# Loading a ranked table in six pieces, more PSUM banks for the queries, and zeros written by ScalarE

### Which function is being tuned?

```python
# L0: sum over edges of edge_weight * (x W + b)[src]   (index sorted the other way)
out = segment_sum(edge_weight[:, None] * hidden[src], dst)
# L1: messages with ReLU, summed by destination
node_messages = relu(concat(x[row], x[col], edge_dist) @ W_msg + b_msg)
aggr = segment_sum(node_messages, col)
new = x @ W_res + relu(concat(x, aggr) @ W_upd + b_upd)
# L2: attention with 4 heads of 32, softmax over the edges of a destination
scores = einsum('ehc,ehc->eh', q[col], k[row]) / sqrt(C)
out = segment_sum(v[row] * softmax_by_segment(scores), col) + x @ Wr + br
# L3: maximum over edges of a message with the weight of the edge's relation
msg = where(rel == r, x[src] @ weight[r] + bias[r])
h = x @ weight[-1] + bias[-1] + segment_max(msg, dst)
x = layernorm(x + layer(x))      # after each layer
```

### What was edited?

In `edges_sum1` the table is loaded in six pieces of 20, 16, 16, 16, 16 and 14 blocks, each with a semaphore. The first is issued after the loads of group 0 and the others one for each quad. TensorE waits for the first piece at group 0, for the second at group 1 and for the others ahead of the last quad of group 1. In `edges_sum1` and `edges_max3` the zeros of `acc` are written by ScalarE (ACT), as a copy of one column of zeros broadcast, where VectorE had a memset. In `edges_attend2` the batches of queries go round four PSUM tiles (the two of `q` and those of `red`) where they had two.

```diff
--- before.py
+++ after.py
@@ -997,7 +997,10 @@
         dist, w_dist, place_row = m.sb("dist", [1, 2, QE]), m.sb("w_dist", [1, D]), m.sb("place_row", [P, P])
         msg_ps, red_ps = ([m.ps(f"{x}{i}", [P, QE]) for i in range(2)] for x in ("msg", "red"))
         place_ps = m.ps("place", [P, QE])
-        consts_in, tab_in, cleared, place_made = m.sem("consts_in"), m.sem("tab_in"), m.sem("cleared"), m.sem("place_made")
+        consts_in, cleared, nil_made, place_made = m.sem("consts_in"), m.sem("cleared"), m.sem("nil_made"), m.sem("place_made")
+        PIECES = [(0, 20), (20, 36), (36, 52), (52, 68), (68, 84), (84, NB)]
+        tab_in = [m.sem(f"tab_in{i}") for i in range(len(PIECES))]
+        nil = m.sb("nil", [P, 1])
         edges_in, dist_in, hot_out = ([m.sem(f"{x}{h}") for h in range(2)] for x in ("edges_in", "dist_in", "hot_out"))
         spread_made, pre_made, msg_made, hot_made, red_made, copied, merged = (m.sem(x) for x in ("spread_made", "pre_made", "msg_made", "hot_made", "red_made", "copied", "merged"))
         block = ctx.enter_context(nc.Block())
@@ -1010,7 +1013,16 @@
                 if isinstance(n, int) and n == 0:
                     sp.dma_start(w_dist[:, :], a["w_dist"]).then_inc(consts_in, 16)
                     sp.dma_start(place_row[:, :], a["place_row"]).then_inc(consts_in, 16)
-                    sp.dma_start(tab[:, 0:NB, :], t["ranked1"][:, 0:D].rearrange("(b p) f -> p b f", p=P)).then_inc(tab_in, 16)
+
+            def load_tab(first):
+
+                def load_piece(n, h, k, j):
+                    i = first + QUADS * n + j if isinstance(n, int) else len(PIECES)
+                    if i < (len(PIECES) if first else 1):
+                        lo, hi = PIECES[i]
+                        sp.dma_start(tab[:, lo:hi, :], t["ranked1"][lo * P:hi * P, 0:D].rearrange("(b p) f -> p b f", p=P)).then_inc(tab_in[i], 16)
+
+                return load_piece
 
             def load(n, h, k):
                 if any_yet(QUADS * free(n)):
@@ -1037,7 +1049,7 @@
                 sp.nop(nofuse=True)
                 sp.dma_start(t["hot"][bass.ds(n, 1), :, j * QE:(j + 1) * QE].rearrange("o p e -> p (o e)"), hot[:, j % 2, :]).then_inc(hot_out[j % 2], 16)
 
-            pipelined(sp, [(at_group(load_ix), -4), (at_group(load), -2), (load_dist, -1), (store_hot, 0)])
+            pipelined(sp, [(at_group(load_ix), -4), (at_group(load), -2), (load_tab(0), -2), (load_dist, -1), (load_tab(1), 0), (store_hot, 0)])
             for h in range(2):
                 sp.wait_ge(hot_out[h], 16 * ((QUADS_IN_ALL + 1 - h) // 2))
 
@@ -1048,8 +1060,7 @@
         @block.tensor
         def _(pe):
             pe.wait_ge(consts_in, 16 * 2)
-            pe.wait_ge(tab_in, 16)
-            pe.wait_ge(cleared, 2)
+            pe.wait_ge(nil_made, 2)
             pe.matmul(place_ps[:, 0:P], keep.ident[:, :], place_row[:, :], start=True, stop=True)
             pe.matmul(place_ps[:, P:P + 2], keep.ident[:, :], keep.iota[:, :], start=True, stop=True).then_inc(place_made, 1)
 
@@ -1057,6 +1068,11 @@
                 q = QUADS * n + j
                 if j == 0:
                     pe.wait_ge(edges_in[h], landed(k, EDGE_DMAS))
+                    if isinstance(n, int) and n < 2:
+                        pe.wait_ge(tab_in[n], 16)
+                if j == QUADS - 1 and isinstance(n, int) and n == 1:
+                    for piece in tab_in[2:]:
+                        pe.wait_ge(piece, 16)
                 blocks = values_of_quad(nc, mybir.EngineType.PE, meta[0:1, h, 0:TILES], j, NB - 1)
                 ps = msg_ps[j % 2]
                 if any_yet(free(q)):
@@ -1087,7 +1103,9 @@
 
         @block.scalar
         def _(act):
-            act.wait_ge(cleared, 2)
+            act.wait_ge(nil_made, 2)
+            act.copy(acc[:, 0, :], nil[:, :].broadcast_to([P, WIDE])).then_inc(cleared, 1)
+            act.wait_ge(cleared, 1)
 
             def relu(n, h, k, j):
                 q = QUADS * n + j
@@ -1115,8 +1133,8 @@
 
         @block.vector
         def _(v):
-            v.memset(tab[:, NB, :], 0.0).then_inc(cleared, 1)
-            v.memset(acc[:, 0, :], 0.0).then_inc(cleared, 1)
+            v.memset(tab[:, NB, :], 0.0).then_inc(nil_made, 1)
+            v.memset(nil[:, :], 0.0).then_inc(nil_made, 1)
             v.wait_ge(place_made, 1)
 
             def spreads(n, h, k, j):
@@ -1154,6 +1172,7 @@
             m.sem(x) for x in ("turned_in", "run_made", "turned", "back_made", "hot_made", "red_made", "copied", "ix_made", "cleared", "run_cleared", "consts_in", "place_made"))
         edges_in, ix_of = ([m.sem(f"{x}{h}") for h in range(2)] for x in ("edges_in", "ix_of"))
         block = ctx.enter_context(nc.Block())
+        nil, nil_made = m.sb("nil", [P, 1]), m.sem("nil_made")
         EDGE_DMAS = 3
 
         @block.sync
@@ -1226,6 +1245,8 @@
 
         @block.scalar
         def _(act):
+            act.wait_ge(nil_made, 1)
+            act.copy(acc[:, 0, :], nil[:, :].broadcast_to([P, WIDE])).then_inc(cleared, 1)
             act.wait_ge(cleared, 1)
 
             def copy_back(n, h, k, j):
@@ -1309,6 +1330,7 @@
         turn_ps, ex_ps = m.ps("turn", [P, QE]), m.ps("ex", [P, QE])
         consts_in, cleared, nil_made, weights_in, own_q_made, tab_made = (m.sem(x) for x in ("consts_in", "cleared", "nil_made", "weights_in", "own_q_made", "tab_made"))
         BATCHES = -(-NB // QUAD)
+        query_ps = [q_ps[0], q_ps[1], red_ps[0], red_ps[1]]
 
         def batch_blocks(i):
 
@@ -1382,10 +1404,10 @@
 
             pe.wait_ge(weights_in, 16 * 2)
             for i in range(BATCHES):
-                if i >= 2:
-                    pe.wait_ge(tab_made, free(i))
+                if i >= len(query_ps):
+                    pe.wait_ge(tab_made, i - len(query_ps) + 1)
                 for c, b in enumerate(batch_blocks(i)):
-                    mm = pe.matmul(q_ps[i % 2][:, c * D:(c + 1) * D], tab[:, b, :], tab[:, NB, :], start=True, stop=True)
+                    mm = pe.matmul(query_ps[i % len(query_ps)][:, c * D:(c + 1) * D], tab[:, b, :], tab[:, NB, :], start=True, stop=True)
                 mm.then_inc(own_q_made, 1)
             pe.wait_ge(tab_made, BATCHES)
 
@@ -1497,7 +1519,7 @@
             for i in range(BATCHES):
                 v.wait_ge(own_q_made, made(i))
                 blocks = len(batch_blocks(i))
-                v.tensor_tensor(tab[:, i * QUAD:i * QUAD + blocks, :], q_ps[i % 2][:, 0:blocks * D].rearrange("p (b f) -> p b f", f=D), q_bias[:, :].unsqueeze(1).broadcast_to([P, blocks, D]), ALU.add).then_inc(tab_made, 1)
+                v.tensor_tensor(tab[:, i * QUAD:i * QUAD + blocks, :], query_ps[i % len(query_ps)][:, 0:blocks * D].rearrange("p (b f) -> p b f", f=D), q_bias[:, :].unsqueeze(1).broadcast_to([P, blocks, D]), ALU.add).then_inc(tab_made, 1)
             v.wait_ge(consts_in, 16 * 2)
 
             def spread_low(n, h, k, j):
```

### Where does the old version spend its time?

The page is one execution under the profiler, slowest core; times in us unless marked ns, Lnnn a source line. Parts: engine busy times, 40 slices in busy tenths (PEclk is TensorE's granted clock), DMA queues, the critical chain, the costliest instruction groups (busy, mean ns, idle before and its releaser), DMA issues. The chain is left out here.

```text
span 9864.2 us, 189262 instructions
## 1 busy us (share of the span) xinstructions
PE 6849.9 (69%) x44907; PEld 5986.6 (61%) x44907; DVE 4868.6 (49%) x10288; ACT 3499.4 (35%) x12056; POOL 7360.2 (75%) x6750
## 2 busy tenths in 40 slices
PE   5655555555544499999999788888888655555554
PEld 3544444444443288888887588888887455555554
DVE  4544444444443633333333677777777533333333
ACT  3222222222221244444444455555555233333333
POOL 4588888888888577777776677777775777777776
PEclk5777777777776799999999998989998877777777
DMA  6344444444444844444444666666665422222222
GB/s 195 45 54 55 54 53 55 54 53 56 53 53 49 248 134 132 135 131 132 134 132 131 182 185 185 185 185 183 185 186 178 148 79 79 82 79 79 82 79 80
DMA packets 1010022, 1129.14 MB, mean 114 GB/s; under 512 B 307273, under 2 KB 748428, under 8 KB 1009615
## 3 DMA queue, kind: packets, MB, share of 16 engines
q0 software_dynamic: 425472, 583.57, 30.3%
q1 hardware_dynamic: 584438, 544.28, 18.4%
HBM read 812.71 MB, written 320.94 MB: 115 GB/s over the span
## 5 line engine op out<-in xcount | busy, mean ns | idle before, releaser
L531 POOL DMA_INDIRECT acc<-edge_sums,edge_ix x1564 | 2412.9, 1543 | 601.8 <-issue 285.3
L985 POOL DMA_INDIRECT edge_rows<-kv,edge_ix x1532 | 1464.7, 956 | 480.8 <-issue 438.7
L985 POOL DMA_INDIRECT edge_rows<-a,edge_ix x1532 | 1445.9, 944 | 478.7 <-issue 451.7
L985 POOL DMA_INDIRECT edge_rows<-types,edge_ix x1532 | 1445.7, 944 | 466.9 <-issue 458.7
L585 PE MATMUL edge_sum_psum<-edge_weighted,edge_equal 128*128 128x128 f32 x3128 | 513.0, 317 | 1337.8 <-ACT edge_weighted L601 1337.8
L585 PEld LDWEIGHTS edge_sum_psum<-edge_weighted,edge_equal 128*128 128x128 f32 x3128 | 466.2, 229 | 1353.2 <-issue 1353.2
L1129 DVE TENSOR_TENSOR edge_spread<-edge_rel,edge_place_psum 128x512 f32<-128x512 bf16 x782 | 502.4, 684 | 1214.3 <-PE edge_msg_psum L1073 1196.4
L574 PE MATMUL edge_row_psum<-edge_tab,edge_spread 128*128 x6256 | 926.1, 309 | 0.0
L574 PEld LDWEIGHTS edge_row_psum<-edge_tab,edge_spread 128*128 128x128 f32 x6256 | 848.7, 218 | 109.2 <-issue 109.2
L1403 PE MATMUL edge_q_psum<-rows_tab,edge_spread 128*128 x6256 | 878.5, 300 | 46.4 <-issue 42.9
L1203 PE MATMUL edge_in_psum<-keep_ident,edge_rows 128*128 128x128 f32 x1564 | 329.6, 347 | 835.9 <-DMA edge_rows<-types,edge_ix 805.4
(11 more groups left out here) (213 smaller groups left out, 13789.8 us busy)
## 6 DMA issues: line engine op xcount, KB each, us to landing
edge_rel<-rel SPq DMA_DIRECT2D x196, 512.0 KB
hot<-edge_hot SPq DMA_DIRECT2D x391, 256.0 KB
edge_hot<-hot SPq DMA_DIRECT2D x391, 256.0 KB
edge_far<-far SPq DMA_DIRECT2D x98, 512.0 KB
edge_rel<-rel SPq DMA_DIRECT2D x391, 128.0 KB
acc<-edge_sums,edge_ix POOLq DMA_INDIRECT x1564
edge_rows<-a,edge_ix POOLq DMA_INDIRECT x1532
edge_rows<-kv,edge_ix POOLq DMA_INDIRECT x1532
```

The lines of the kernel that those rows point to most:

```text
L531: pool.indirect_dma_start(out=t[f"acc{e % ACCS}"][:, :], out_offset=bass.IndirectOffsetOnAxis(ap=ix[:, h, e:e + 1], axis=0), in_=sums[:, h ...
L985: pool.indirect_dma_start(out=self.rows[:, h, e, :], out_offset=None, in_=table[:, :], in_offset=bass.IndirectOffsetOnAxis(ap=ix[:, h, e:e ...
```

### What were the times without the change?

| what | us |
|---|---|
| time, median of three runs | 9870.43 |
| time of the profiled execution, and its span | 9865.99, 9864.2 |
| POOL busy in the span | 7360.2 (75%) |
| PE busy in the span | 6849.9 (69%) |
| edges_sum1: first gather, last gather issued | 3420.39, 5383.71 |
| edges_sum1: one gather of POOL (L985), mean | 0.944, with 0.30 idle ahead of most |
| edges_sum1: PE waited for gathered rows (L1065), from 3450 to 5390 | 31.6, in 46 waits |
| edges_max3: PE waited for gathered rows (L1203), from 7800 to 9600 | 758.6, in 358 waits |

### Did it help?

The edit hardly moved the run time (-0.19%).

The kernel after takes 9848.08 us (median of 16 runs, 9835.93 to 9859.95), the kernel before 9866.48 us on the same chips (16 runs, 9859.77 to 9874.38). The ratio is 0.9981 with a 95% interval of 0.9973 to 0.9989: 18.4 us less, with an interval of about 11 to 27 us.

A forecast was written before the change was run, and what follows sets the result against it. The prediction took GpSimd to set the pace where the change acts in edges_sum1 and throughout edges_max3. Savings of 11.8 us and 6.6 us, with 0 us from edges_attend2, sum to 18.4 us: 9852 us, range 9845 to 9863 us.

The forecast's parts named there:

- Two terms: GpSimd's stall at group 2 in edges_sum1, 11.8 us, and the gather held in edges_max3, 6.6 us.
- the third term: In edges_attend2, four PSUM tiles remove a wait that isn't there, as TensorE is busy without a gap: 0 us.
- The step that was too narrow: In edges_sum1, GpSimd's own stall of 12.07 us was ended by the load of group 2's indices; removing it saves 11.8 us.
- delay it by 6 us: In edges_sum1, pieces sharing the queue delay the index load by some 6 us, leaving part of the first term; no separate chance.
- The held gather: In edges_max3, VectorE's memset of 10.62 us holds up one gather of 7.55 us; ScalarE's copy removes 6.6 us.
- another cause: In edges_max3, the held gather isn't due to the memset, and the time is 9859 us; no separate chance given.
- the lower sum: Whole kernel: both savings arrive, 11.8 + 6.6 = 18.4 us, giving 9852 us.

### Why was the prediction right, and which of its steps were not?

The forecast was 9852 us, 18.4 us less than before; the medians show 18.4 us less (9848.08 against 9866.48). That they agree to 0.1 us is luck, as the interval of the difference goes from 11 to 27 us; the traces' 17.8 us are the better witness. Two terms carried the forecast, and both were of the right size. Their causes were told only in part, and the third term rested on a misread row.

**The main cause.** In the phases that gather rows GpSimd issues one gather about every 1.25 us, and its unbroken row of 1,564 gathers sets the length of edges_sum1 and edges_max3. The change took two interruptions away. In edges_sum1 GpSimd stood idle for 12.07 us ahead of its third group and now for 0.30: first to last gather fell from 1963.3 to 1951.9 us. In edges_max3 one gather took 7.55 us and now 0.94: from 1958.0 to 1951.6 us. Together 17.8 us.

**The pieces and the index load.** The prediction said that a smaller first piece starts TensorE some 18 us earlier, that SyncE, which issues loads and stores in a fixed order, then reaches the load of the third group's indices in time, and that this, not TensorE's own start, is worth 11.8 us. TensorE's first quad started 10.6 us after the first gather, where it had been 31.1 us, and the idle time fell by 11.8 us. The moment of the start was as forecast (3431 is 10.6 us after the first gather) by two errors that cancel: the first piece took up to 9.3 us to land and not 5.8, a size got by scaling the whole table's time, and it was issued 1.3 us after the first gather and not some 4.8 as the forecast implies. The step that was too narrow is that the stall belongs to that one load. With this load alone moved forward the kernel took 9866.25 us against 9866.6, and a stall of 11.02 us stood at the next group. With all index loads of the phase moved forward, and TensorE starting as late as ever, the kernel took 9856.28 us against 9867.73 and the phase's gathers 8.4 us less. So the tie is SyncE's order, for every group: TensorE's late start delays each store, and each index load has its place behind a store. An earlier start of TensorE loosens it for all groups at once.

**How near this was to a miss.** The prediction allowed that the pieces, sharing the queue with the index load, delay it by 6 us and so leave part of the gain out. They did delay it: the load was issued 17.1 us after TensorE's first quad started in the kernel before, 21.5 us in the kernel after. With the pieces alone, zeros still by VectorE, TensorE started 3.2 us later than with the whole change and a stall of 3.66 us was left, ended 6.2 us after the load's issue; the kernel took 9856.85 us against 9866.6. In the kernel after, the load is issued 7.9 us ahead of its use. ScalarE's zeros in edges_sum1, to which the prediction gave no value, are by these stalls worth 3.4 us of that phase's 11.4; they weren't run alone.

**The held gather.** The prediction laid it to VectorE's memset, and sized it at 6.6 us; first to last gather fell by 6.4 us. The size was right, the cause wrong. By the prediction's own words another cause meant 9859 us; the time came out at the lower sum only because the change took this cause away as well, and that is luck. With the same memset of 10.62 us but VectorE's addition to the own weights moved ahead of it, no gather was held (1951.2 us from first to last). With an addition of two SBUF operands put behind the memset of edges_sum1, where nothing had been held, the first gather took 13.79 us. What keeps the gather out is a VectorE instruction with two SBUF operands that is ready to run but queued behind a long one: six traces with that order in edges_max3 hold one gather each, for 7.54 to 8.80 us, and three without it none. An instruction with one SBUF operand that waited behind the same memset, ready by estimate before the memset began, held none. The change did good because with ScalarE writing the zeros nothing long is ahead of that addition. The Trainium skill, page "SBUF — State Buffer", section "Who interferes with whom", says that a VectorE instruction with two SBUF inputs contends with a GpSimd instruction that reads SBUF, and that one with at most one SBUF input, outside its two-port modes, does not. The runs agree with both halves, since gathers pass the memset at 0.94 us and are stopped with the addition. The addition itself took only 0.23 us, so the hold lasted as long as the addition waited in the queue.

**The four PSUM tiles.** The prediction said that they remove a wait that isn't there, 0 us, because one row showed TensorE busy without a gap for 25.95 us. That step failed. The batches came 0.90 and 1.05 us apart, 0.97 on average, and come 0.89 us apart with four tiles: a wait of 0.15 us stood in every second batch, inside a row that merges 196 matmuls. What was right is that it hardly matters: from TensorE's first query matmul to VectorE's last batch it took 26.4 us and takes 25.7, and with the four tiles alone the kernel took 9863.54 us against 9866.6, an interval of 0.9988 to 1.0006 that includes no change.

**What remained open.** The gain at each median is known to some 8 us, so the split of the 18.4 us rests on the traces' spans. Whether the hold of a gather needs two SBUF operands rests on one run and an estimate; a one-operand instruction in the addition's own place wasn't tried. It wasn't tried either whether more or smaller pieces would leave the index loads more room.

### What carries over to other kernels?

When one engine's unbroken stream sets a phase, look for what interrupts it, and follow an interruption to the order of the queue that feeds it: moving the one late load only moved the stall to the next group (11.02 us of 12.07), while moving all such loads forward left 3.87 us of it, and starting the slow engine earlier left none. Keep short VectorE instructions with two SBUF operands from queueing behind long ones while GpSimd issues gathers; putting the addition first cost nothing here (9860.49 us against 9867.73). Don't read a merged row as proof that an engine never waits: take the start-to-start spacing of its consumer.

### What did the runs show of the hardware that was not expected?

- Beside a queued VectorE addition of 0.23 us a GpSimd gather took up to 13.79 us, because the hold lasts from when the addition is ready in the queue, through the memset ahead of it.
- The median of one gather differs between executions, 0.944 us in most and 0.947 us in two (spacing 1.2486 and about 1.251 us). Over 1,563 spacings that is some 4 us a phase, a part of the 9 to 25 us by which runs of one kernel differ here.
- A small index load took 3.6 us from issue to the end of the wait for it in the kernel before, and 6.2 us with the table's pieces ahead of it in the queue.
- With the table in one piece, SyncE's row for the load issued right behind it lasted 23.32 us; with pieces in the queue, rows of its stores lasted up to 3.65 us (4.84 us with the pieces alone), where they had taken 0.34 to 0.37.
